# The attention steps of eight heads, written out instead of looped

### What does this kernel compute?

```python
mixed = hidden_states @ Wqkv.T + bqkv
z = hidden_states @ Wz.T + bz
y = causal depthwise conv of 4 taps over time (mixed) + conv_b
q, k, v = split(silu(y)); q = l2norm(q) * DK ** -0.5; k = l2norm(k)
def step(state, inp):                      # over time
    q_t, k_t, v_t, g_t, b_t = inp
    state = state * jnp.exp(g_t)[..., None, None]
    kv_mem = jnp.einsum('bhk,bhkv->bhv', k_t, state)
    delta = (v_t - kv_mem) * b_t[..., None]
    state = state + k_t[..., None] * delta[:, :, None, :]
    return state, jnp.einsum('bhk,bhkv->bhv', q_t, state)
core = rms_norm(outs) * norm_w * silu(z)
x = layernorm(x + core @ Wout.T + bout)
```

### What does the change do?

`run_steps` is called by each of the five engines with its own `step`. Its Fori loop over heads 1 to 6 becomes a Python loop, so that `hk` is a plain number in all 32 steps. All awaited values and addresses are then constants in the instructions, no engine branches in this part, and each engine's program has the four steps of a head eight times where it had them three times. The work and its order are as before.

```diff
         def run_steps(eng, step):
 
-            for pair in range(PAIRS):
-                step((0, pair), first=pair == 0, last=False)
-            with eng.Fori(1, HK - 1) as hk:
+            for hk in range(HK):
                 for pair in range(PAIRS):
-                    step((hk, pair), first=False, last=False)
-            for pair in range(PAIRS):
-                step((HK - 1, pair), first=False, last=pair == PAIRS - 1)
+                    step((hk, pair), first=(hk, pair) == (0, 0), last=(hk, pair) == LAST)
```

### Where does the old version spend its time?

How to read it: one execution, slowest core, us unless ns; L and a number is a source line. 1 busy time by engine, 2 the same in 40 slices (tenths; PEclk the granted TensorE clock), 3 DMA queues, 4 the chain that set the end, 5 groups by cost and what they waited for, 6 DMA issues and landing times. The chain is left out here.

```text
span 2217.2 us, 37610 instructions
## 1 busy us (share of the span) xinstructions
PE 1738.1 (78%) x9298; PEld 1238.6 (56%) x9299; DVE 1146.7 (52%) x2918; ACT 1049.3 (47%) x3034; POOL 1106.3 (50%) x1614
## 2 busy tenths in 40 slices
PE   6599999899899899999989999863002877777893
PEld 4366666666566566656656666652002666665773
DVE  4456666565666566666656665548201333333446
ACT  2366566566656666665656566530000222222353
POOL 2656565565566565655655565513773000126426
PEclk7699999999999999999999999875556999999997
DMA  4111112121112112111211211101223555668734
GB/s 162 40 43 53 48 45 57 26 68 50 33 49 63 39 39 74 31 47 44 54 46 46 59 45 47 39 2 43 104 104 116 175 175 172 200 202 258 220 119 121
DMA packets 248181, 186.23 MB, mean 84 GB/s; under 512 B 120752, under 2 KB 221360, under 8 KB 247728
## 3 DMA queue, kind: packets, MB, share of 16 engines
q1 hardware_dynamic: 208048, 125.27, 20.0%
q0 software_dynamic: 12288, 33.57, 4.9%
q10 hardware_dynamic: 27648, 25.18, 3.3%
HBM read 95.34 MB, written 88.61 MB: 83 GB/s over the span
## 5 line engine op out<-in xcount | busy, mean ns | idle before, releaser
L1639 PE MATMUL ps<-cst,xr 128*128 128x128 f32 x384 | 80.2, 292 | 220.4 <-DMA xr<-pairs 219.9
L1672 PE MATMUL ps<-we,xeT 128*128 x768 | 215.2, 405 | 31.1 <-issue 20.6
L1575 POOL DMA_INDIRECT early<-pairs,idx x80 | 75.8, 948 | 325.5 <-DMA pairs<-yr 291.5
L1196 POOL TENSOR_TENSOR gm<-cst,sc 128x512 f32<-128x512 f32 x64 | 78.5, 1246 | 258.9 <-DVE sc L941 258.9
L1217 POOL TENSOR_TENSOR tmp<-Zb 64x14 f32<-64x14 f32 (+6 forms) x448 | 168.7, 377 | 64.0 <-DMA Zb<-blocks_in 30.9
L1220 POOL TENSOR_TENSOR Zb<-Zb,tmp 64x14 f32<-64x14 f32 (+6 forms) x448 | 173.2, 387 | 35.1
L1672 PEld LDWEIGHTS ps<-we,xeT 128*128 128x128 f32 x768 | 151.7, 203 | 65.7 <-issue 40.9
L1639 PEld LDWEIGHTS ps<-cst,xr 128*128 128x128 f32 x384 | 48.8, 149 | 248.7 <-DMA xr<-pairs 235.8
L925 DVE SCALAR_TENSOR_TENSOR yc<-raw,pkq,yc 128x512 f32<-128x512 f32 x192 | 170.1, 886 | 11.1 <-ACT yc L693 7.2
L1730 DVE COPY xeT<-ps 128x256 f32<-128x256 f32 x192 | 80.5, 419 | 183.6 <-PE ps L1639 183.3
L402 PE MATMUL proj<-xT,wv 128*128 128x512 f32 x256 | 169.0, 798 | 0.0
(11 more groups left out here) (218 smaller groups left out, 4297.8 us busy)
## 6 DMA issues: line engine op xcount, KB each, us to landing
pairs<-zeros SPq DMA_DIRECT2D x24, 1024.0 KB, 4.5
xr<-pairs SPq DMA_DIRECT2D x192, 128.0 KB, 2.7
we<-w_e SPq DMA_DIRECT2D x64, 384.0 KB, 3.3
pairs<-yr ACTq DMA_DIRECT2D x192, 128.0 KB, 2.6
blocks_in<-LT SPq DMA_DIRECT2D x64, 256.0 KB, 2.3
XT<-blocks_out SPq DMA_DIRECT2D x128, 64.0 KB, 2.4
XTp<-blocks_out SPq DMA_DIRECT2D x128, 32.0 KB, 2.0
wkq<-w_kq SPq DMA_DIRECT2D x8, 256.0 KB, 2.7
```

What stands on the lines that cost most here:

```text
L1196: pt_(gm[:, g].rearrange("p (v c) t -> p v c t", v=2), uinc.unsqueeze(1).unsqueeze(1).to_broadcast([P, 2, 2, P]), src.unsqueeze(3).to_broa ...
L1639: m = nc.tensor.transpose(PS[u % 2][:, k * P:(k + 1) * P], xr[u % U][:, k * P:(k + 1) * P], ident)
L1672: m = nc.tensor.matmul(PS[2 + u % 2][:, 0:2 * INTER], xeT[u % 2][:, k * P:(k + 1) * P], we[:, bass.ds(at[k], 2 * INTER)], start=k == 0, st ...
```

### How fast was the old version?

| | |
|---|---|
| median of 3 runs | 2208.96 us (2199.86 to 2218.58) |
| the profiled execution's own time | 2219.14 us |
| its span in the profile | 2217.2 us |
| PE busy | 1738.1 us (78%) |
| DVE busy | 1146.7 us (52%) |
| ACT busy | 1049.3 us (47%) |
| POOL busy | 1106.3 us (50%) |
| instruction queues (q8, q14) | 2.22 MB in 197 packets |

### What did the forecast say?

TensorE was taken to set the pace in the attention part, busy 159.59 of 174.00 us per turn. Five branches at 1.0 to 1.6 us give 5 to 8 us, taken as 7: from 2208.96 to 2202 us, range 2190 to 2214 us.

### What happened to the run time?

Change in run time: -0.93%.

| | before | after |
|---|---|---|
| median | 2209.43 us (2199.39 to 2218.81, 10 runs) | 2187.78 us (2182.17 to 2198.57, 10 runs) |
| profiled execution's own time | 2219.14 us | 2182.17 us |
| span in the profile | 2217.2 us | 2180.4 us |
| mean granted clock of that execution | 0.871 | 0.884 |

The ratio of after to before is 0.9907, with a 95% interval of 0.9878 to 0.9936. The medians differ by 21.65 us. The two profiled executions differ by more (36.8 us), because the one of before is longer than each of its kernel's ten runs and the one of after is the fastest of its ten; sizes are therefore taken from the medians, and the traces are read for where time goes.

The account below looks back on a forecast made before the run.

Parts of the forecast that it names:

- the stall was there: Attention loop's five backward branches: TensorE idles waiting for no other engine, 3.07 us at one turn, 13.2 us in all.
- the register waits inside the steps: Steps of the attention loop: these waits cost nothing visible, matmuls follow each other as closely in the loop as outside.
- The clock, a term missing from the sum: Attention part: the prediction counted only idle time at the branches and gave no size for a change of TensorE's clock.
- half of the stall would be given back: Step after each branch: shorter because other engines catch up, leaving 1.0 to 1.6 us gain per branch, 7 us in all.
- the expert part is untouched: Expert part of the kernel: the change was claimed to leave it as it was.
- The way to the other side: Six more heads of straight code to fetch: at 43.90 us per step, a head takes 175.6 us, the kernel about 2218 us.

### Why was the prediction wrong?

The forecast was 2202 us, a gain of 7 us with a range down to 2190 us; measured were 2187.78 us, a gain of 21.65 us (ratio 0.9907, 0.9878 to 0.9936).

**The main causes.** There are two, of about equal size. The first is the stall at the loop's branch. At each of the five backward branches TensorE, which sets the pace, had a packet of its code loaded again and stood idle for 2.4 to 3.1 us, 13.2 us in all. Straight code has no branch, and these idle times are gone: the same place in the changed kernel has 0.15 us. With the loop kept and only a hint added to its branch, TensorE's code was not loaded again, and the kernel took 2195.49 us, ratio 0.9953 (0.9933 to 0.9973). The price is cleanest where the clock is mostly out of play: with the sums of squares made 64 columns wide, the looped kernel took 2160.07 us and the straight one 2147.76 us, 12.3 us apart, or 10.4 us by their ratios to the kernel before on each chip (0.9781 and 0.9734). That is about half of the measured gain. The second cause is that TensorE's clock was at its lower level for less time in the straight kernel, 9 to 12 us less by the split below.

**That the stall was there, and why: right.** The prediction read 3.07 us of TensorE waiting for nothing at a loop turn, counted 13.2 us over five turns, and took them for a cost of the loop. The runs with and without the branch's hint confirm it, and the register waits inside the steps cost nothing that can be seen, as it said: a hinted, looped step takes 40.33 us at full clock, a straight one 40.47 us.

**The clock, a term missing from the sum: the step that failed.** The prediction added up the stalls and nothing else, and so put a change of TensorE's clock at nothing, without a reason. Split each execution into span times (1 - granted clock), lost to the lower level, and the rest, at full speed. In 6 more runs of the changed kernel the lost time averages 259.6 us, against 271.3 us in the 9 runs of the kernel before beside them: 11.7 us less, while the time at full speed falls by 9.2 us. In the changed kernel's first ten runs it is 263.8 us, against 272.6 us in 25 other runs of the kernel before: 8.8 us less, with 7.5 us at full speed. So most of the 14.65 us of gain that the forecast lacked is the clock. A step is 40.47, 42.1 or 43.7 us long, as its mean clock is 1.00, 0.96 or 0.92. In both traces of the changed kernel 9 of the 24 steps at the places of the loop have 1.00, in the four traces of looped kernels with the narrow sums 0 to 5. Where the clock falls in a step, it does so in the same place, 22.7 to 24.8 us behind its first tail matmul and right after a stretch of narrow matmuls, and with the sums of squares there made 64 columns wide the straight kernel went to 2147.76 us.

**That half of the stall would be given back: wrong in its reasons, and near in its size by luck.** The prediction cut 13.2 us to 7 us, on two readings. It said that the step after a stall is shorter because the other engines catch up, and it compared a turn of the loop (174.00 us) with four straight steps of 43.10 or 43.90 us. Both readings mixed up the stall with the clock. These straight steps ran at granted clocks of 0.94 and 0.93; a straight step at 1.00 takes 40.47 us. In the looped kernel with wide sums, where three steps in a row have a clock of 1.00, the step with a stall of 2.25 us takes 42.60 us and the one behind it 40.67 us, no shorter than the plain 40.44 us. What is given back is about 0.1 us in each step, by which steps of the loop are shorter at equal clock, some 2 to 3 us over 24 steps. The stalls were worth 7.5 to 12.3 us by the different measures, where the forecast had 7. The step length should have been compared only between rows with the same granted clock.

What decides in which steps the clock falls, the traces don't show: steps of the same code in one execution of the changed kernel have different clocks, 40.47 us at 1.00 and 43.68 us at 0.92.

**What stays open.** Why straight code is granted more clock. A stall itself can be followed by a fall of the clock: behind the stall that ends at 1112.71 us of the kernel before, four matmuls of a projection took 3.46 us instead of 1.98 us, at a granted clock of 0.50. But it did so at one of that execution's five stalls only. Taking the stalls away alone (the hinted loop) lowered the clock's share by only 2.5 us, within the uncertainty of 1 to 3 us of each mean, and that kernel's steps still took 13.6 to 15.0 us more than the straight kernel's, at a mean clock of 0.94 against 0.95 and 0.96. So most of the clock's gain comes with something else in the straight code. The steps also differ a little in length (40.33 us in the hinted loop and 40.47 us in straight code, at full clock); whether that matters for the clock, no run shows.

**The rest of the forecast.** That the expert part is untouched was right: 764.05 us before, 766.33 us after. The way to the other side, that more code would be fetched and slow the steps down, did not come: straight code runs with 142 packets of instructions where the loop needed 197.

**Which engine's loop matters.** With only TensorE looped the kernel took 2205.12 us against 2205.09 us, so all of the gain was gone. With only the other four looped it took 2200.4 us against 2205.09 us, ratio 0.9979 (0.9959 to 1.0000): at one turn ScalarE stood idle for 2.45 us at its own branch and held TensorE up for 1.60 us. The stalls of the engines overlap at one seam, so the gain came only with the loop gone, or hinted, on all engines.

### What carries over to other kernels?

Look for "issue" idle time at the seam of a loop on the engine that sets the pace, multiply it by the number of turns, and discount it only by what steps of equal granted clock show to be given back: here 12.5 to 13.8 us of idle time were worth 7.5 to 12.3 us. Remove the branch (or hint it) on every engine that takes part, since either side was enough to bring a stall back: 13.8 us of TensorE's idle time with its loop alone, 11.4 us of ScalarE's with the loops of the other four. Before lengths of steps are compared at all, sort them by granted clock: here it moves a step by up to 3.2 us of 43.7 us, more than the stall that was looked for. And give the clock a line of its own in the sum, even if only as a range, where it falls in some steps and not in others.

### What did the runs show of the hardware?

- The stall of one engine after a backward branch was some 2.5 us (TensorE 12.5 to 13.8 us over five turns, ScalarE 11.4 us over five). A packet of TensorE's code starts at each of TensorE's five stalls in the kernel before. Straight code did not pay it here: through 32 written-out steps TensorE's projections had no such wait.
- With a hint on the branch the stall was gone: no "issue" wait ahead of the projections in that kernel, and 10 us of gain. No packet of TensorE's code was loaded from 380 to 1240 us, where the kernel before loaded 44.
- Matmuls of 64 columns in place of 1 column cost little themselves (a full-clock step is 40.54 us instead of 40.47 us), and left TensorE's clock at 1.00 in 18 of 24 steps: 212.8 us lost to the clock instead of 259.6 us, 2147.76 us in all. That is 40.02 us below the changed kernel, nearly twice the gain of the change under study.
